# Mask of a windowed attention score: eight 32-query products in the score's own tiling instead of two 128-query products

## The chip, the cores and the metric

The kernel runs on one core of one Trainium2 chip. The metric is device time in microseconds (us) of one execution. Lower is better. The engines are TensorE (PE in the profile, with its weight loads as PEld), VectorE (DVE), ScalarE (ACT), GpSimd (POOL) and SyncE (SP), which issues the DMAs.

## The reference

The input is x of shape (4, 1024, 128). A bidirectional Mamba block comes first, then six layers of a small transformer, and the change lies in the attention of those layers. Cut to what matters:

```
for i in range(DEPTH):                       # 6 layers
    x = attn_layer(shift_tokens(x), Wqkv[i], q_scale[i], k_scale[i], Wo[i]) + x
    x = ffn_layer(shift_tokens(x), ...) + x

# local attention: 16 heads of 64, windows of w = 32 queries; the keys of a window
# are those of the window before it and its own, 64 in all
mask = (it < jb) | (it > jb + w) | (jb == -1)
sim  = einsum('bhwie,bhwje->bhwij', bq, bk2) * QK_SCALE
sim  = where(mask, -finfo.max, sim)
attn = softmax(sim, -1)
out  = einsum('bhwij,bhwje->bhwie', attn, bv2)
```

The mask depends only on the place of query and key in their window. It is the same for every head, every tile and every layer, but for the first window of a sequence, which has no window before it.

## The kernel before

The program has two parts. The Mamba part takes the first 1060 us or so, and the change does not touch it. The transformer part works through 4096 tokens in each of 6 layers: 32 tiles of 128 tokens a layer (192 tiles in all) for the attention, and chunks of 512 tokens (48 in all) for the feed-forward. Each engine runs a list of stages written out by hand (`PE_ORDER`, `ACT_ORDER`, `DVE_ORDER`, `POOL_ORDER`) that repeats once a chunk, with lags, so that stages of several tiles and chunks are in flight at a time. Engines meet through semaphores.

For one tile TensorE runs: `project0` and `project1` (line 1043, products of 512 columns in float32r), `head_turn0` to `head_turn3` (line 1054, transposes of q and k), `row_turn` (line 1065), `score` (lines 1078 and 1093), `mix` (line 1105, probabilities times rows), and `output` (line 1116, 16 products with the folded weights `w_vo`). Per chunk the feed-forward adds lines 1123, 1129, 1141 and 1154.

`score(tile)` waits until ScalarE has copied the turned heads and has read the scores of the tile before, and then fills two PSUM banks, one (`S + 0`) for the heads whose rows lie in partitions 0 to 63, the other (`S + 1`) for those in partitions 64 to 127:

- Line 1078 writes the mask, as a product: the stationary operand is `sight_rows` (33 rows by 128 queries, a one-hot row for each place in the window plus a row for the first window of a sequence), the moving operand is `sight_hidden` (33 rows by 512 columns: 8 heads of 64 keys, 0 or -1e30), both bf16. There is one such product a bank, with `start=True`.
- Line 1093 adds the scores on top: 8 pairs of heads, 4 windows and 2 halves make 64 products of 64 rows, 32 queries and 64 keys (32 keys in the first window of a sequence), in float32. Window `w` writes partitions 32w to 32w+31, half `h` reads rows 64h to 64h+63. So they use eight tiles of the array, each 64 rows by 32 columns.

In the trace a float32 product stands as two weight loads and two matmuls ("passes"), so the 64 products of line 1093 stand as x128; a bf16 product stands as one of each.

Behind `score`, VectorE takes the maxima of the two banks (`find_max`, line 1396), ScalarE the exponents (`exponent`, line 1246, 16 activations), VectorE the sums, and GpSimd scales the probabilities.

Of the kernel before, what the change touches and what calls it, by code (L numbers as in the profile page):

```python
# [651 lines left out]
DEPTH, HEADS, HEAD_DIM, WINDOW = 6, 16, 64, 32  # L652
# [6 lines left out]
SEQ_TILES = SEQ // P  # L659
# [3 lines left out]
WINDOWS = P // WINDOW  # L663
# [164 lines left out]
def transformer(nc, ctx, consts, xa, xb, resid, kept, kept_stored, hbm, out, stored):  # L828

    def sb(name, shape, dt=F32):  # L830
        return ctx.enter_context(nc.sbuf_tensor(name, shape, dt))
# [20 lines left out]
    sight_rows = sb("sight_rows", [P, 2, P], BF16)  # L852
    sight_hidden = sb("sight_hidden", [P, BANK], BF16)
# [22 lines left out]
    ps = ctx.enter_context(nc.psum_tensor("ps", [P, 8, BANK], F32))  # L876
    A, S, T = 0, 2, 4
# [22 lines left out]
    def after(eng, *producers):  # L900
        for name, k in producers:
            eng.wait_ge(done[name], k + 1)
# [20 lines left out]
    def place(tile):  # L923
        return tile // TILES, tile % TILES, tile % 2

    with nc.Block() as block:
# [63 lines left out]
        def _(pe):  # L990
# [77 lines left out]
            def score(tile):  # L1068
                l, t, odd = place(tile)
                after(pe, ("copy_heads0", tile), ("copy_heads1", tile), ("copy_heads2", tile), ("copy_heads3", tile))  # L1070
                if tile:
                    after(pe, ("exponent", tile - 1))
                else:
                    pe.wait_ge(const_loaded, 64)
                    pe.wait_ge(x_ready, CHUNKS)
                for h in range(2):
                    rows_h = slice(64 * h, 64 * h + WINDOW + 1)
                    pe.matmul(ps[:, S + h, :], sight_rows[rows_h, int(t % SEQ_TILES == 0), :], sight_hidden[rows_h, :],  # L1078
                              start=True, stop=False, skip_group_check=True)
                for a in range(PAIRS):  # L1080
                    for w in range(WINDOWS):
                        for h in range(2):
                            rows_h = slice(64 * h, 64 * h + 64)
                            own = k_t[rows_h, tile % K_RING, a, w * WINDOW:(w + 1) * WINDOW]
                            first = a * 2 * WINDOW
                            if w == 0 and t % SEQ_TILES == 0:
                                first, keys = first + WINDOW, own
                            elif w:
                                keys = k_t[rows_h, tile % K_RING, a, (w - 1) * WINDOW:(w + 1) * WINDOW]
                            else:  # L1090
                                back = k_t[rows_h, (tile - 1) % K_RING, a, P - WINDOW:P].offset
                                keys = bass.AP(own.tensor, back, [own.ap[0], (own.offset - back, 2), (1, WINDOW)])
                            last = pe.matmul(ps[w * WINDOW:(w + 1) * WINDOW, S + h, first:(a + 1) * 2 * WINDOW],  # L1093
                                             q_t[rows_h, odd, a, w * WINDOW:(w + 1) * WINDOW], keys, start=False, stop=True,
                                             skip_group_check=True)
                last.then_inc(done["score"], 1)
# [50 lines left out]
            def ff_output(chunk):  # L1147
# [5 lines left out]
                for k, (lo, m) in enumerate(HIDDEN_PARTS):  # L1153
                    last = pe.matmul(bank, w2[0:m, l % 2, k, :], hidden[k][:, :], start=k == 0, stop=k == 2)  # L1154
                last.then_inc(done["ff_output"], 1)

            stages = {"in_centre": in_centre, "in_variance": in_variance, **indexed("fold", fold, 2), **indexed("project", project, 2), **indexed("head_turn", head_turn, 4),
                      "row_turn": row_turn, "score": score, "mix": mix,
                      "output": output, "mean": mean, "variance": variance,
                      **indexed("gate", hidden_part("gate", HIDDEN), 3), **indexed("value", hidden_part("value", 0), 3),  # L1160
# [522 lines left out]
```

## Time and profile before

| | |
|---|---|
| median of 3 runs | 3925.72 us (3923.69 to 3927.97) |
| span of the profiled execution | 3921.5 us |
| median less that span | 4.2 us |
| TensorE busy, whole span | 3707.5 us, 95% |
| GpSimd, VectorE, ScalarE busy | 83%, 85%, 74% |
| transformer part | from about 1060 us to the end |
| share of TensorE in the chain that ended last | 68% |

The profile gives no time of its own for its execution besides the span, which runs from the first to the last instruction of the program; the runs are timed around the whole program, and their median stands 4.2 us above that span. "Chain" is the chain of work that ended last, followed back from the last instruction. "Busy" times of TensorE overlap from one matmul to the next, since the ends are modelled with the time that the result takes to leave the array; starts are the better guide.

### The profile page before, as it was taken

Reading aid. Unit: us, or ns where it says so; the run is one execution under the profiler, and the core shown is the slowest. Engines: PE = TensorE matmul, PEld = TensorE weight load, DVE = VectorE, ACT = ScalarE, POOL = GpSimd, SP = SyncE. Lnnn points to the kernel's source line nnn. Section 1 sums busy time; section 2 is a strip of 40 time slices with the busy share of each in tenths; the row PEclk is TensorE's granted clock in tenths of the full one; section 3 lists DMA queues with packets and bytes.
Section 4 is the critical chain, followed back from the end, with each engine's and each line's share of the span. In section 5 each row is a group of like instructions: output and inputs, shape, how many; then the busy total and the mean of one; then the engine's idle time right before and its main releaser. Section 6 shows DMA issues by size and latency. Waiting matters only on the chain.

```text
span 3921.5 us, 110568 instructions
## 1 busy us (share of the span) xinstructions
PE 3707.5 (95%) x43392; PEld 2518.5 (64%) x43392; DVE 3319.6 (85%) x3407; ACT 2915.4 (74%) x6890; POOL 3241.5 (83%) x2370
## 2 busy tenths in 40 slices
PE   7889989988789999999999999999999999999997
PEld 2333333333377777777777777777767777777775
DVE  4999999999688888888888887888878888788885
ACT  7555445553388887888888887888878888888885
POOL 3888888888698888888888888888888888888883
PEclk8999998998899999999999999999999999999999
DMA  1221222212100000000000000000000000000001
GB/s 68 73 76 70 76 71 75 76 71 83 50 16 2 16 3 2 17 2 16 3 6 13 2 16 2 6 13 3 16 2 6 13 2 16 2 6 2 2 3 44
DMA packets 31567, 102.12 MB, mean 26 GB/s; under 512 B 4676, under 2 KB 6600, under 8 KB 30928
## 3 DMA queue, kind: packets, MB, share of 16 engines
q1 hardware_dynamic: 31056, 95.05, 7.0%
q8 instruction: 352, 5.77, 0.6%
q14 instruction: 159, 1.30, 0.1%
HBM read 90.32 MB, written 4.72 MB: 24 GB/s over the span
## 4 chain that ended last, share of the span: by engine, by line
PE 68%; issue 2%; ACT 2%; DVE 0%; POOL 0%; POOLq 0%; ACTq 0%; DVEq 0%
PE ps L1116 17%; PE ps L1043 13%; PE ps L1105 9%; PE ps L1054 8%; PE ps L1093 7%; PE ps L1141 5%; PE ps L1154 3%; PE ps L1078 2%; PE ps L1065 1%; PE ps L1123 1%; PE ps L1129 1%; ACT prob L1246 0%; PE ps L1023 0%; ACT mixed L1255 0%; ACT w_qk L1175 0%
## 5 line engine op out<-in xcount | busy, mean ns | idle before, releaser
L1521 POOL TENSOR_TENSOR resid<-resid,sq 128x1024 f32<-128x1024 f32 x384 | 910.8, 2377 | 3.4 <-DVE sq L1376 2.9
L626 POOL TENSOR_TENSOR read<-state,c_row 128x1024 f32<-128x1024 f32 x256 | 719.8, 2831 | 153.9 <-DVE state L588 84.9
L1543 POOL TENSOR_TENSOR resid<-resid,rnorm 128x1024 f32<-128x1024 f32 x384 | 725.0, 1904 | 18.1 <-POOL rnorm L1535 0.4
L1116 PE MATMUL ps<-mixed,w_vo 128*128 128x128 f32 x6144 | 720.7, 276 | 3.0 <-ACT mixed L1255 2.8
L1116 PEld LDWEIGHTS ps<-mixed,w_vo 128*128 128x128 f32 x6144 | 711.5, 193 | 12.9 <-issue 4.6
L1043 PE MATMUL ps<-w_qk,xs_parts 128*128 128x512 f32 x2304 | 634.6, 411 | 35.4 <-issue 18.1
L1246 ACT ACTIVATE prob<-ps,stat 128x64 f32<-128x64 f32 x3072 | 653.5, 385 | 0.7 <-DVE stat L1396 0.5
L1376 DVE TENSOR_TENSOR sq<-ps,rope_l 128x1024 f32<-128x1024 f32 x384 | 462.4, 1204 | 101.5 <-ACT sq L1208 101.2
L393 PE MATMUL mamba_ps<-read,ident 128*128 128x512 f32 x1024 | 509.6, 638 | 15.4 <-POOL read L626 15.4
L1389 DVE TENSOR_TENSOR resid<-ps,rope_l 128x1024 f32<-128x1024 f32 x384 | 464.3, 1209 | 66.9 <-ACT sq L1208 59.7
L1043 PEld LDWEIGHTS ps<-w_qk,xs_parts 128*128 128x128 f32 x2304 | 412.4, 191 | 148.6 <-issue 73.8
L1550 POOL TENSOR_TENSOR prob<-prob,stat 128x1024 f32<-128x1024 f32 x192 | 366.1, 1907 | 165.3 <-DVE stat L1407 165.3
L1208 ACT ACTIVATE sq<-ps 128x1024 f32<-128x1024 f32 x384 | 395.7, 1030 | 141.3 <-PE ps L1043 111.8
L1255 ACT COPY mixed<-ps 128x512 f32<-128x512 f32 x768 | 399.5, 602 | 111.8 <-PE ps L1105 111.7
L522 ACT ACTIVATE decay<-dt,neg_a 128x1024 f32<-128x1024 f32 x256 | 280.4, 1143 | 268.1 <-DVE state L588 212.6
L1353 DVE TENSOR_REDUCE ssq<-sq 128x16 f32<-128x1024 f32 x384 | 465.7, 1213 | 6.1 <-ACT sq L1208 1.7
L1054 PE MATMUL ps<-ident,resid 128*128 128x128 f32 x3072 | 414.4, 275 | 13.7 <-ACT w_vo L1190 13.1
L588 DVE TENSOR_TENSOR_SCAN state<-decay,mamba_ps 128x1024 f32<-128x1024 f32 x176 | 396.3, 2274 | 3.7
L1054 PEld LDWEIGHTS ps<-ident,resid 128*128 128x128 f32 x3072 | 351.3, 141 | 74.6 <-issue 60.8
L1105 PE MATMUL ps<-prob_t,rows 32*128 32x512 f32 x3072 | 385.2, 613 | 4.1 <-DVE xb L1424 1.6
L393 PEld LDWEIGHTS mamba_ps<-read,ident 128*128 128x128 f32 x1024 | 196.9, 202 | 283.5 <-issue 247.1
L1230 ACT COPY q_t<-ps 128x512 f32<-128x512 f32 x384 | 230.9, 602 | 127.0 <-PE ps L1054 125.0
(138 smaller groups left out, 5676.8 us busy)
## 6 DMA issues: line engine op xcount, KB each, us to landing
c_row<-c_rows SPq DMA_DIRECT2D x128, 512.0 KB, 3.6
w_stage<-w_qk_hbm SPq DMA_DIRECT2D x12, 512.0 KB, 4.7
vo_stage<-w_v_hbm SPq DMA_DIRECT2D x6, 512.0 KB, 3.7
vo_stage<-w_o_hbm SPq DMA_DIRECT2D x6, 512.0 KB, 4.6
xn<-x_hbm SPq DMA_DIRECT2D x4, 512.0 KB, 6.6
kept<-resid SPq DMA_DIRECT2D x8, 256.0 KB, 4.4
resid<-kept SPq DMA_DIRECT2D x8, 256.0 KB, 4.0
out_hbm<-resid SPq DMA_DIRECT2D x8, 256.0 KB, 2.0
```

Of the source, the lines that this page charges most:

```text
L393: last = pe.matmul(y_ps[h][:, c, :], ident[:, :], read[:, h, g % 2, cols(c)], start=False, stop=n == LAST)
L626: pool.tensor_tensor(read[:, h, g % 2, :], state[:, h, g % 2, :], c_row[:, g % C_AHEAD, :], ALU.mult).then_inc(done[f"rd{h}"], 1)
L1043: last = pe.matmul(ps[:, A + c, :], xs_parts[:, odd, xpart, :], w_qk[:, wpart, cols], start=k == 0, stop=k == 2)
L1054: last = pe.transpose(bank[:, j * P:(j + 1) * P], qk[:, tile % 2, col:col + P], ident[:, :])
L1105: last = pe.matmul(banks[w], rows[rows_w, tile % 2, own, :], prob_t[rows_w, tile % 2, :, own, :], start=own == 0, stop=own == 1)
L1116: last = pe.matmul(bank[:, 0:P], w_vo[:, l % 2, head_at(place_h), :], mixed[:, odd, place_h, :], start=place_h == 0, stop=place_h == HEADS ...
L1246: last = act.activation(prob[:, tile % 2, place_h, :], score_ps[:, place_h, :], ACT.Exp, bias=stat[:, tile % 2, 0, place_h:place_h + 1])
L1353: dve.tensor_reduce(ssq[:, tile % 2, part * HEADS:(part + 1) * HEADS, 0], sq[:, 0, :].rearrange("p (h d) -> p h d", d=HEAD_DIM), AX_X, ALU ...
L1376: dve.tensor_tensor(sq[:, 1 + part, :].rearrange("p (h s d) -> p h s d", s=2, d=HEAD_DIM // 2), swapped, table(part, 1, tile).rearrange("p ...
L1389: dve.tensor_tensor(qk[:, tile % 2, part * INNER:(part + 1) * INNER].rearrange("p (h d) -> p h d", d=HEAD_DIM), heads_ps.rearrange("p (h d ...
L1521: pool.tensor_tensor(qk[:, tile % 2, cols], qk[:, tile % 2, cols], sq[:, 1 + part, :], ALU.add).then_inc(done[f"rotated{part}"], 1)
L1543: pool.tensor_tensor(heads, heads, norms, ALU.mult).then_inc(done[f"normed{part}"], 1)
```

## The change

Line 1078 becomes a loop over the four windows. Each product has the same moving operand (all 512 columns) but only 32 of the 128 queries as stationary operand, and it writes only its 32 partitions of the bank. The values written are the same.

```diff
                 for h in range(2):
                     rows_h = slice(64 * h, 64 * h + WINDOW + 1)
-                    pe.matmul(ps[:, S + h, :], sight_rows[rows_h, int(t % SEQ_TILES == 0), :], sight_hidden[rows_h, :],
-                              start=True, stop=False, skip_group_check=True)
+                    for w in range(WINDOWS):
+                        queries = slice(w * WINDOW, (w + 1) * WINDOW)
+                        pe.matmul(ps[queries, S + h, :], sight_rows[rows_h, int(t % SEQ_TILES == 0), queries], sight_hidden[rows_h, :],
+                                  start=True, stop=False, skip_group_check=True)
                 for a in range(PAIRS):
```

Everything else, the semaphores and the order of the stages among it, stays as it was. The two lines that come in move the score products from line 1093 to line 1095.

## Rows read from the trace of the kernel before

**Rows 1.** The page: busy time (share of the span) x instructions.

```profile
PE 3707.5 (95%) x43392; PEld 2518.5 (64%) x43392; DVE 3319.6 (85%) x3407; ACT 2915.4 (74%) x6890; POOL 3241.5 (83%) x2370
```

**Rows 2.** Busy us by engine (x instructions), granted TensorE clock, DMA, in stretches.

```profile
core 0: us, PE busy (x) PEld busy (x) DVE busy (x) ACT busy (x) POOL busy (x), PEclk, DMA share, GB/s
1100.00:1580.00 480.00, 468.13 (x7021) 362.51 (x7017) 401.02 (x469) 399.06 (x1069) 415.07 (x354) 0.99 0.03 9
...
2050.00:2510.00 460.00, 452.64 (x6840) 350.60 (x6842) 387.46 (x456) 384.42 (x1020) 395.29 (x337) 1.00 0.02 7
...
3430.00:3880.00 450.00, 445.11 (x6676) 343.20 (x6675) 372.97 (x442) 377.78 (x1015) 370.11 (x312) 1.00 0.03 8
```

**Rows 3.** TensorE's waits, 1060 us to the end: total us, times, longest.

```profile
PE ps L1043 <- issue: 18.1, 7, 3.6
PE ps L1054 <- ACT w_vo L1190: 13.1, 10, 1.3
...
PE ps L1093 <- issue: 3.7, 11, 0.6
```

**Rows 4.** The chain, 2018 to 2024.5 us: start us, us, what.

```profile
2018.41 1.41 PE ps L1043 x6
2019.82 1.93 PE ps L1105 x16
2021.75 0.32 PE ps L1078 x2
2022.07 1.41 PE ps L1093 x91
2023.48 0.37 PE ps L1065 x2
```

**Rows 5.** TensorE's weight loads in order of time, same stretch: start, us, what, [idle before].

```profile
2017.92 0.30 PEld L1116 LDWEIGHTS ps<-mixed,w_vo 128*128 128x128 f32 x2
2018.14 1.24 PEld L1043 LDWEIGHTS ps<-w_qk,xs_parts 128*128 128x128 f32 x6
2019.75 0.31 PEld L1105 LDWEIGHTS ps<-prob_t,rows 32*128 32x128 f32 x8 [0.37 <-issue]
...
2021.67 0.10 PEld L1078 LDWEIGHTS ps<-sight_hidden,sight_rows 33*128 33x128 bf16 x2 [0.76 <-issue]
2022.00 1.32 PEld L1093 LDWEIGHTS ps<-k_t,q_t 64*32 64x32 f32 x128 [0.23 <-issue]
2023.41 0.20 PEld L1065 LDWEIGHTS ps<-ident,xa 128*128 128x128 f32 x2
2023.58 0.90 PEld L1054 LDWEIGHTS ps<-ident,resid 128*128 128x128 f32 x8
2024.45 0.19 PEld L1043 LDWEIGHTS ps<-w_qk,xs_parts 128*128 128x128 f32 x1
```

**Rows 6.** The last matmul of line 1043 ahead of line 1105 there.

```profile
2019.42 0.40 PE L1043 MATMUL ps<-w_qk,xs_parts 128*128 128x512 f32 x1
```

**Rows 7.** The chain at 2014.84: start us, us, what.

```profile
2014.84 3.57 PE ps L1116 x32
```

**Rows 8.** Line 1093 alone, windows that all begin with one score stage.

```profile
core 0: us, PE busy (x) PEld busy (x), PEclk, DMA share, GB/s
2022.00:2022.06 0.06, 0.06 (x8) 0.06 (x14) 1.00 0.00 0
2022.00:2022.13 0.13, 0.13 (x16) 0.13 (x24) 1.00 0.00 0
2022.00:2022.19 0.19, 0.19 (x24) 0.19 (x32) 1.00 0.00 0
2022.00:2022.24 0.24, 0.24 (x32) 0.24 (x33) 1.00 0.00 0
```

**Rows 9.** The instructions of line 1078, whole trace.

```profile
L1078 PE MATMUL ps<-sight_hidden,sight_rows x384: 386/387/607, 1072.1 to 3863.4; 33*128 33x512 bf16 x192
```

**Rows 10.** TensorE in order of time around another score stage.

```profile
1279.82 0.39 PE L1078 MATMUL ps<-sight_hidden,sight_rows 33*128 33x512 bf16 x2
1280.14 1.30 PE L1093 MATMUL ps<-k_t,q_t 64*32 64x64 f32 x107
1282.03 0.42 PE L1093 MATMUL ps<-k_t,q_t 64*32 64x64 f32 x21 [0.60 <-issue]
```

**Rows 11.** The page: the DMA queue that brings TensorE's instructions.

```profile
q8 instruction: 352, 5.77, 0.6%
```

## The prediction

> **What bounds the kernel now.** I read the page first. TensorE is busy 95% of the span and no other engine is above 85% [rows 1]. [...]
>
> The chain then gives the price of the stage: mask 0.32 us, scores 1.41 us [rows 4]. There are 384 mask products, two to a stage, so 192 stages [rows 9]. The whole mask is 192 x 0.32 = 61 us. That is all that could be won.
>
> What are the 0.32 us made of? [...] The two masks start together (the matmuls of both are one row of 0.39 us, each lasting 0.387 [rows 9, 10]): they lie in different row halves of the array and run side by side. [...]
>
> [...] Where line 1116 gives way to 1043, and 1065 to 1054 to 1043, all in 128 by 128 tiling, the next loads follow with no idle time, though float32 and float32r change places [rows 5]. Where the shape of the tile changes, the queue of loads stands idle: 0.37 us ahead of line 1105, 0.76 ahead of 1078, 0.23 ahead of 1093. [...]
>
> **What the change does.** Before, the stage passes three such changes: into 64x128 for the mask, into 64x32 for the scores, out again. After, mask and scores share 64x32, so one of the three goes. The one ahead of the mask and the one behind the scores stay.
>
> *Removed*: about 0.10 us, 192 times, at most 20 us in all.
>
> *Added*: six more products, six weight loads and six matmuls. The first eight passes of a score stage, on eight different tiles, all start within 0.06 us, so at most 0.008 us from one to the next; I take 0.007 [rows 8]. [...] So all eight tiles stream at once at full rate, each with its own moving data, four of them in each row half. Eight masks should thus take the time of one plus a stagger of 7 x 0.007 = 0.05 us. [...]
>
> *New stage.* [...] I take **0.085**, with 0.06 and 0.105 as bounds.
>
> *Where it is lost.* Some score stages run out of instructions. At 1280.14 the scores run to 107 passes and then TensorE idles 0.60 us with nothing to wait for [rows 10]. Instructions come in 352 transfers of 5.77 MB together, 16 KB each [rows 11]; 5.77 MB over the 86,784 loads and matmuls [rows 1] is 64 to 66 bytes each, so one transfer holds about 256, and one mask and score stage uses 260 in 1.7 us. It is the only stretch so dense. Such a stage ends when its transfer comes, and a saving ahead of it is lost. Eleven stages show idle time [rows 3]; since a modelled end hides gaps up to some 0.2 us, I take 25 (an estimate). The change raises the 260 to 272, which makes a stall slightly likelier, but it also shifts where the transfers' borders fall among the stages. I book nothing for that and plus or minus 4 us on the range.
>
> *Sum.* (192 - 25) x 0.085 = 14.2 us. Of this I take 95%, since the waits at layer borders [rows 3] are set by other engines and will take back a little: 13.5 us. The span goes from 3921.5 to 3908.0 and, with the 4.2 us between span and median, the median to **3912**. The other engines carry no new work; `find_max` and what follows start earlier by the same 0.085 us a tile, 0.6% of a tile's 14.9 us (some 2860 us of the transformer over 192 tiles), far inside their slack.
>
> **Rivals.**
>
> *The gain is eaten (no change).* If six more products cost more than 0.05 us before the first score can start, say because a bf16 mask and a float32 score share the tiling but the array is still emptied between them, then the stage is 0.32 + 6 x 0.007 = 0.36 us, +0.04, and the time 3925.7 + 8 = 3934. For it: no row shows bf16 and float32 following each other in one tiling. Against: float32r and float32 do, without a gap. A milder form, a partial drain or more instruction stalls, takes 6 to 14 us off the gain and lands at 3918 to 3926.
>
> *The instruction supply sets the stage's end (slower).* After the first 32 passes the stage slows: 96 passes in 1.41 - 0.24 - 0.14 (the last streaming and drain) = 1.03 us, 0.021 us a product instead of 0.013. If this is the rate at which products reach the array and the reserve of 32 passes isn't refilled while the masks stream, six more products cost 6 x 0.021 = 0.13 us, against 0.085 saved: +0.045 us a stage, +9 us, 3934. It decides from the point where fewer than about 24 passes are ready when the first score starts. Against it: ahead of most masks stands line 1105 with 16 passes in 1.93 us [rows 4], so the reserve has ample time to fill, and the masks' own 0.21 us of streaming give time for 10 products.
>
> *Column tiles of one row half take turns (much slower).* The change issues the four masks of half 0 one after the other, then those of half 1. If a load cannot enter a row half in which a matmul streams, four masks take 4 x 0.21 us: +0.64 - 0.11 = +0.53 us a stage, +102 us, 4028. Against it: eight passes in 0.06 us can't be had if the four in a half take turns (that would be 0.21 us) [rows 8]. [...]
>
> **Chances.** A measurement of this kernel tells 0.2% (8 us) from no change. Forecast (drain gone, gain of 8 to 20 us): 0.74. Eaten to within 8 us either way: 0.15. Slower by over 8 us: 0.11, of it 0.07 for the supply or a drain that stays with added stalls, 0.04 for taking turns. The range: the upper gain, 192 x 0.105 = 20 us, with 2 to 3 us of scatter and of luck in the stalls, gives 3903; on the other side I go to 3925, no gain at all, which leaves out the slower cases.
>
> **What would show it.** Right: the first weight load of line 1095 comes 0.21 to 0.29 us after the first mask load (0.32 before) with next to no idle time ahead of it in the loads' queue; the chain has about 0.24 us for the mask line; the 1.41 us of the scores stay or shrink to 1.38; the eight masks start within 0.05 us. Wrong: 0.36 us from first mask load to first score (the drain stays), a mask stage near 0.9 us (turns), scores longer than 1.45 us or many more waits "issue" at the score line (supply). A TensorE that is busy clearly less than 98% of the transformer part would mean that the saved time turned into a wait.

## The result: 0.45% slower, where 0.35% faster was forecast

The changed kernel takes 3945.83 us (median of 4 runs, 3934.49 to 3950.76) against 3926.84 us before (4 runs, 3923.69 to 3928.83). The ratio is 1.0045 with a 95% interval of 1.0027 to 1.0064. The forecast was 3912 us in a range of 3903 to 3925. The four runs spread over 16 us, where the four of before spread over 5; but 19 other runs of the kernel before, taken beside runs 5 to 7 below, go from 3914.60 to 3933.39 us, so the spread is no mark of the change. The profiled execution is the fastest of the four, with a span of 3932.7 us, 11.2 us above that of before.

The page of the changed kernel, busy times and the queue of TensorE's instructions, against [rows 1, 11]:

```profile
PE 3685.6 (94%) x44544; PEld 2523.7 (64%) x44544; DVE 3321.2 (84%) x3407; ACT 2916.5 (74%) x6890; POOL 3244.5 (83%) x2370
...
q8 instruction: 361, 5.91, 0.6%
```

TensorE is busy 22 us less than before, in a span that is 11 us longer. So the products got cheaper, as forecast, and TensorE now waits. Both halves can be seen. First the weight loads around an ordinary stage of the changed kernel, to be held against [rows 5]:

```profile
2051.04 0.11 PEld L1080 LDWEIGHTS ps<-sight_hidden,sight_rows 33*32 33x32 bf16 x8 [0.76 <-issue]
2051.06 1.50 PEld L1095 LDWEIGHTS ps<-k_t,q_t 64*32 64x32 f32 x128
2052.65 0.42 PEld L1054 LDWEIGHTS ps<-ident,resid 128*128 128x128 f32 x4
```

and the matmuls of the same stage:

```profile
2051.04 0.41 PE L1080 MATMUL ps<-sight_hidden,sight_rows 33*32 33x512 bf16 x8
2051.26 1.46 PE L1095 MATMUL ps<-k_t,q_t 64*32 64x64 f32 x128
2052.66 0.66 PE L1054 MATMUL ps<-ident,resid 128*128 128x128 f32 x4
```

The loads of the scores follow those of the mask after 0.02 us, with no idle time: the drain (the idle time of the loads where the tiling changes, 0.23 us ahead of line 1093 in [rows 5]) is gone, between bf16 and float32 too. The first score matmul starts 0.22 us after the mask (0.32 before), and the next stage begins after 2052.65 - 2051.04 = 1.61 us instead of 2023.41 - 2021.67 = 1.74. Over all 192 stages the median from the first mask load to the first load of the next stage went from 1.734 to 1.618 us. That is 0.116 us saved a tile, 192 x 0.116 = 22 us, more than I had asked for.

Now TensorE's waits, 1060 us to the end, to be held against [rows 3]:

```profile
PE ps L1095 <- issue: 27.2, 35, 1.7
PE ps L1043 <- issue: 19.5, 9, 3.6
PE ps L1054 <- ACT w_vo L1192: 13.1, 10, 1.3
```

The score line stood idle for 3.7 us in eleven places before. Now it is 27.2 us in 35 places, with nothing to wait for that the profile shows, and the longest is 1.7 us. The other rows moved by less than 2 us. One such place, TensorE in order of time:

```profile
2150.38 2.35 PE L1054 MATMUL ps<-ident,resid 128*128 128x128 f32 x20
2152.66 0.41 PE L1080 MATMUL ps<-sight_hidden,sight_rows 33*32 33x512 bf16 x8
2152.88 1.31 PE L1095 MATMUL ps<-k_t,q_t 64*32 64x64 f32 x111
2155.94 0.35 PE L1095 MATMUL ps<-k_t,q_t 64*32 64x64 f32 x17 [1.75 <-issue]
```

and the same stretch by windows (PE, PEld, DVE, ACT, POOL busy, clock, DMA share, GB/s):

```profile
2152.88:2153.40 0.52, 0.52 (x63) 0.52 (x51) 0.52 (x1) 0.52 (x2) 0.52 (x1) 1.00 0.00 0
2153.40:2154.42 1.02, 0.79 (x79) 0.63 (x65) 1.02 (x2) 0.44 (x1) 1.02 (x1) 1.00 0.06 16
2154.42:2155.94 1.52, 0.00 (x0) 0.00 (x0) 1.52 (x4) 1.07 (x3) 1.11 (x3) 1.00 0.00 0
```

The only DMA is one transfer of the instruction queue at the start of the second window (16 GB/s over 1.02 us is 16 KB). It begins when less than half of the 128 score passes have been issued (63 matmuls stand in the first window, eight masks among them), and 2.5 us later the last 17 passes come. TensorE ran out of instructions: that is a reading so far, and a count below bears it out.

How many instructions come with a transfer can be counted in the traces. A float32 product stands there as two loads and two matmuls (the 64 score products of a tile as 128 and 128), every other product or transpose as one of each (the twelve float32r products of a tile as 12 and 12, its 16 head transposes as 16 and 16), and a wait that stands alone as one instruction. Before, 86,784 loads and matmuls and 3481 instructions that only wait or drain make 90,265 of TensorE; changed, it is 89,088 and again 3481, so 92,569. All ten traces, the eight runs below among them:

| kernel | TensorE's instructions | divided by 256 | transfers on q8 |
|---|---|---|---|
| before, runs 2 and 3 | 90,265 | 352.6 | 352 |
| changed, runs 1 and 4 | 92,569 | 361.6 | 361 |
| runs 5 and 8 | 90,193 | 352.3 | 352 |
| run 6 | 90,321 | 352.8 | 353 |
| run 7 | 87,889 | 343.3 | 343 |

The change brings 2304 instructions and nine transfers: 256 to each. The bytes say the same: 5.77 MB over 90,265 instructions is 64 bytes each (66 over the loads and matmuls alone), and 352 transfers of 16 KB hold 256 of those each. The crossing shown above cost 1.75 us.

The places can be counted too. I numbered TensorE's instructions in the order of the trace (from 0, behind the drain that stands first) and took each step of over 0.15 us between the starts of two neighbouring passes inside a score stage (the median step is 0.01 us). There are 21 in the trace before and 40 in the changed one, and in all 61 the late pass is number 192 or 193 counted modulo 256. (I take the offset from 0 to mean that the first block begins ahead of the first instruction in the trace.) In the eight runs below 188 of 189 such steps stand at the same two numbers. So these stalls are the borders of the transfers.

That suggested the theory of the experiments. A chunk of four tiles held 1786 instructions before, six short of seven transfers (1792). So the borders between transfers moved by only six instructions from one chunk to the next, and they stayed where they did little harm: a few longer turns at the changes of layer take the drift back, and the score stages behind 20 transposes (class 2 below) all have their border, as the places just counted show it, 21 to 161 instructions behind their first mask. Six more products a tile make it 1834, 42 more than seven transfers, and now the borders wander through all the stages.

### The profile page after: what moved, and what is told of

Same layout as the page of the kernel before. It is cut to its first block, busy times and chain, and to the rows that moved or that the text cites. A ratio compares the mean times of both kernels' runs of the same rounds, so it can differ in the third digit from the quotient of the medians.

```text
span 3932.7 us, 112872 instructions
## 1 busy us (share of the span) xinstructions
PE 3685.6 (94%) x44544; PEld 2523.7 (64%) x44544; DVE 3321.2 (84%) x3407; ACT 2916.5 (74%) x6890; POOL 3244.5 (83%) x2370
## 4 chain that ended last, share of the span: by engine, by line
PE 67%; issue 3%; POOL 2%; ACT 1%; DVE 0%; POOLq 0%; DVEq 0%; ACTq 0%
PE ps L1118 17%; PE ps L1043 13%; PE ps L1107 9%; PE ps L1054 8%; PE ps L1095 6%; PE ps L1143 5%; PE ps L1156 3%; PE ps L1080 2%; PE ps L1065 1%; PE ps L1131 1%; PE ps L1125 1%; POOL resid L1523 1%; POOL resid L1545 0%; PE ps L1023 0%; ACT prob L1248 0%
## 5 line engine op out<-in xcount | busy, mean ns | idle before, releaser
L522 ACT ACTIVATE decay<-dt,neg_a 128x1024 f32<-128x1024 f32 x256 | 280.4, 1143 | 268.7 <-DVE state L588 213.2
```

## Experiments

I call **A** the theory that the place of the borders decides, and **B** the plain rival that the new mask and score stage (272 instructions, shorter) is itself too dense. (A score stage has 260 or more instructions, so a border falls into every one. What can differ is how far into the stage.) The four score stages of a chunk differ in what stands ahead of them: three follow `mix` (16 passes in 1.9 us), one follows 20 transposes (2.35 us for 40 instructions), as in the stall above. I call that one class 2.

All expectations were written before the runs. The verdicts rest on the time against the kernel before, on the row of the waits for instructions at the score line, and on the time by which score stages overrun: from the start of the first score pass to that of the last, against the median of the same trace, where it is over 0.1 us more. The row shows less than the overrun, since the modelled ends hide a part (a score matmul lasts 0.224 us in the mean, the next one starts 0.010 us after it in the median). By overrun the kernel before loses 9.8 us in 24 stages and the changed kernel 36.3 us in 41.

### 1. The kernel before, with waits that do nothing

```diff
                                      start=place_h == 0, stop=place_h == HEADS - 1)
                 last.then_inc(done["output"], 1)
+                for _ in range(24):
+                    pe.wait_ge(const_loaded, 64)
```

(In the trace these 24 stand as 12 instructions a tile: those that only wait go from 3478 to 5782, 12 x 192 more.)

> The kernel before with nothing added but 12 instructions a tile that do nothing: waits on a semaphore that was reached long ago, issued behind the 16 products of the output stage, where TensorE has 3.57 us of work queued. A chunk of four tiles then holds 1834 instructions of TensorE instead of 1786, as in the changed kernel, while the mask (two products, 64x128) and its drain stay. Theory A (the borders of the 256-instruction transfers now fall where the score stages are, whatever the instructions are): score stages stall about as often as in the changed kernel, 40 or more of 192 by over 0.1 us, and the time is 3926 + 10 to 30 = 3936 to 3956 us. Theory B (it is the mask stage itself that is too dense, 272 instructions and shorter): nothing changes in the score stages and the time is 3926 to 3930 us.

Measured: 3949.09 us (3941.11 to 3955.16), ratio 1.0061 (1.0041 to 1.0081). The wait row of its score line:

```profile
PE ps L1093 <- issue: 18.7, 26, 1.6
```

The old mask, the old drain, the old score stage, and 12 empty instructions a tile, put where TensorE has 3.57 us of work in hand: the loss is as large as that of the change. 26 places show idle time; by the starts in the trace 39 stages overrun, by 27.0 us in sum, where 40 or more had been expected. The time is where A put it. B had it at 3926 to 3930 and is out as the main cause. That the 12 instructions cost time merely by being there is answered by run 8, where the same 12 cost none that shows.

### 2. The changed kernel with three score products less

```diff
                         for h in range(2):
+                            if a == PAIRS - 1 and 2 * w + h in (3, 5, 7):
+                                continue
                             rows_h = slice(64 * h, 64 * h + 64)
```

> The changed kernel with three of the 64 score products of each tile left out (their scores are missing in the output), so that a tile and a chunk hold as many instructions as before (443 to 450, 1786) and the drain between mask and scores is gone. Score stages: 61 products are 0.06 us shorter (12 us over all). Theory A: stalls fall back to those of the kernel before (some 10 us in all), the 0.117 us a tile that the undisturbed stages of the changed kernel show are won: 3926 - 22 - 12 = 3892 us. Theory B (a shorter mask and score stage outruns its instructions whatever the count): stalls stay near 36 us, 3915 to 3920 us.

Measured: 3902.79 us (3900.33 to 3911.51), ratio 0.9948 (0.9930 to 0.9966). Idle for instructions at the score line:

```profile
PE ps L1097 <- issue: 11.0, 23, 1.1
```

Faster by 0.5% with the count back at 1786, though by 11 us less than A had it: the stalls fell from 27.2 to 11.0 us, not to the 3.7 of before. By overrun it is 20.1 us in 36 stages against 9.8 in 24, with the borders at the same places as before. So B has a share of its own: the shorter stage stalls more often at the same borders, here for some 10 us. (The three products gave 0.04 us a stage, 1.618 to 1.580 us in the median, so 7 us and not 12.)

### 3. The mask of window 0 alone, in the new tiling

```diff
-                    for w in range(WINDOWS):
+                    for w in range(1):
...
-                                             q_t[rows_h, odd, a, w * WINDOW:(w + 1) * WINDOW], keys, start=False, stop=True,
+                                             q_t[rows_h, odd, a, w * WINDOW:(w + 1) * WINDOW], keys, start=a == 0 and w > 0, stop=True,
```

> The changed kernel with the mask products of window 0 alone, two instead of eight, in the 64x32 tiling; windows 1 to 3 go unmasked and begin with their first score product. As many instructions as before, drain gone, all 64 score products there. Theory A: 3926 - 20 to 25 = about 3903 us with stalls near 10 us. Theory B: stalls of 20 us or more in the score stages, 3912 us or more. If the drain were not what was saved, 3926 or more.

Measured: 3904.84 us (3903.55 to 3909.33), ratio 0.9952 (0.9934 to 0.9970).

```profile
PE ps L1095 <- issue: 7.5, 19, 1.2
```

As to time this is near the prediction's kernel without its side effect: as many instructions as before, all 64 scores, no drain. It leaves out the mask of windows 1 to 3. It wins 21 us and keeps the waits at 7.5 us (by overrun 12.9 us in 26 stages). So the drain is worth what the trace of the changed kernel shows. Six masks more beside the first two cost nearly nothing: the stages of this run and of the changed kernel have the same median of 1.62 us from first mask load to next stage.

### 4. The kernel before with three score products issued twice

```diff
-                            last = pe.matmul(ps[w * WINDOW:(w + 1) * WINDOW, S + h, first:(a + 1) * 2 * WINDOW],
...
+                            for _ in range(2 if a == PAIRS - 1 and 2 * w + h in (3, 5, 7) else 1):
+                                last = pe.matmul(ps[w * WINDOW:(w + 1) * WINDOW, S + h, first:(a + 1) * 2 * WINDOW],
...
```

> The kernel before with three score products of each tile issued twice (their scores count double in the output): 12 more instructions a tile in the densest stretch, 1834 a chunk, the old mask and its drain. The three products cost 0.06 us a tile, 12 us. Theory A: stalls as in the changed kernel, another 10 to 30 us: 3948 to 3968 us. If the stalls came from the new form of the mask and not from the count: 3938 us.

Measured: 3974.96 us (3968.55 to 3980.10), ratio 1.0127 (1.0109 to 1.0146).

```profile
PE ps L1094 <- issue: 18.0, 24, 1.7
```

Above even A's range by 7 us. The expectation had the price of the products wrong: issued twice, the three cost 0.148 us a stage and not 0.06 (the median from first mask load to next stage is 1.882 us, 1.734 before), which is 28 of the 49 us. The overrun of the score stages is 28.8 us in 42 stages, 19 more than before. Together that is 47. The stalls don't come from the mask's new form.

### 5. The changed kernel, complete, with fewer waits

The traces show each engine working through its list in order: the 6890 instructions of ScalarE, the 3407 of VectorE and the 2370 of GpSimd follow one another in the same order in all ten. So a wait for a stage of ScalarE implies every earlier one of its list. I let TensorE wait for the latest only, and never twice; its instructions that only wait fall from 3478 to 1102:

```diff
     def after(eng, *producers):
+        if eng is nc.tensor:
+            for e, i, (name, k) in pe_after(*producers):
+                eng.wait_ge(done[name], k + 1)
+                reached[e] = i
+            return
         for name, k in producers:
             eng.wait_ge(done[name], k + 1)
...
+    PLACE = {x: (e, i) for e, seq in enumerate((PE_SEQ, ACT_SEQ, DVE_SEQ, POOL_SEQ)) for i, x in enumerate(seq)}
+    reached = {}
+    def pe_after(*producers):
+        last = {}
+        for x in producers:
+            e, i = PLACE[x]
+            if i > max(reached.get(e, -1), last.get(e, (-1, None))[0]):
+                last[e] = (i, x)
+        return [(e, i, x) for e, (i, x) in last.items()]
...
     def ff_added(eng, chunk):
+        if eng is nc.tensor:
+            if chunk > reached.get("ff", -1):
+                eng.wait_ge(x_ready, chunk + 1)
+                reached["ff"] = chunk
+            return
```

> The changed kernel, complete, without the waits of TensorE that an earlier or later wait on the same engine's list already implies (an engine works its list in order, so the last of four copies implies the other three). That takes about 50 waiting instructions out of each chunk: 1784 to 1785 instead of 1834, close to seven transfers of 256 (1792), as the kernel before with 1786. The score stages behind 20 transposes (class 2 of 4, the ones that stalled for over a microsecond in the changed kernel) then begin 52 to 152 instructions behind a border all the way. Theory A (place of the borders): none of those 48 stages stalls, stalls of 8 to 16 us in all, time 3926 - 22 + 0 to 6 = about 3906 us. Theory B (density of the stage): stalls near 36 us as in the changed kernel, 3935 us or more.

Measured: 3889.82 us (3883.42 to 3895.67), ratio 0.9913 (0.9887 to 0.9940). Its page, and its wait row:

```profile
PE 3673.2 (95%) x44544; PEld 2519.6 (65%) x44544; DVE 3319.1 (85%) x3407; ACT 2911.4 (75%) x6890; POOL 3240.0 (83%) x2370
...
q8 instruction: 352, 5.77, 0.6%
```

```profile
PE ps L1116 <- issue: 0.9, 1, 0.9
```

The same products as in the changed kernel, 56 us faster than it and 0.87% faster than the kernel before. The stalls are gone to 0.9 us, below those of the kernel before. By overrun it is 2.7 us in nine stages, 7 us less than before. This is better than A had it (3906), by 16 us, so something beside the place of the borders is at work too.

### 6. The same, shifted by half a transfer

```diff
             for name, k in PE_SEQ:
                 stages[name](k)
+                if name == "output" and k < 16:
+                    for _ in range(16):
+                        pe.wait_ge(const_loaded, 64)
```

> The same kernel with 8 do-nothing instructions behind each of the first 16 output stages, 128 in all and none after: from the fifth chunk on every tile has the same instructions as in the run beside it, only half a transfer further on. Class 2 then begins 180 to 253 instructions behind a border. Theory A: most of some 40 such stages stall by 0.5 to 2 us each, 20 to 50 us more than without the shift: 3926 to 3956 us. Theory B and every theory in which counts or densities matter and places don't: the same time as without the shift, within 6 us.

Measured: 3936.87 us (3921.63 to 3942.74), ratio 1.0024 (1.0010 to 1.0037).

```profile
PE ps L1116 <- issue: 27.3, 32, 1.3
```

A class 2 stage in it:

```profile
2030.98 2.35 PE L1075 MATMUL ps<-ident,resid 128*128 128x128 f32 x20
2033.26 0.41 PE L1101 MATMUL ps<-sight_hidden,sight_rows 33*32 33x512 bf16 x8
2033.49 1.30 PE L1116 MATMUL ps<-k_t,q_t 64*32 64x64 f32 x109
2035.65 0.41 PE L1116 MATMUL ps<-k_t,q_t 64*32 64x64 f32 x19 [0.86 <-issue]
```

This is the cleanest of the pairs: from the 17th tile on the two programs are instruction for instruction the same, and the one that stands 128 instructions further on is 47 us slower, with 27.3 us of visible idle time at the score line against 0.9. In run 5 such a stage has its 128 passes in one row of 1.46 us. By overrun it is 36.1 us against 2.7, and 34.0 of it in class 2. No count and no density can do that.

### 7. The kernel before, complete, with fewer waits

The edit of run 5, in the kernel before.

> The kernel before, complete, without the same implied waits: 1736 to 1737 instructions a chunk instead of 1786, with nothing else changed. TensorE has less to issue. Theory A: 1736 is 56 short of seven transfers, so the score stages again begin everywhere between two borders, stalls grow as in the changed kernel: 3936 to 3950 us, slower than before with fewer instructions. Theory B (fewer instructions, less dense): 3926 us or less.

Measured: 3916.92 us (3904.04 to 3922.07), ratio 0.9978 (0.9964 to 0.9992).

```profile
PE ps L1114 <- issue: 7.3, 11, 2.1
```

A's expectation failed here. With the borders wandering by some 55 instructions a chunk the visible stalls did double, to 7.3 us with one of 2.1, but not fivefold, and the time fell by 9 us. By overrun it is 11.1 us in 14 stages, against 9.8 in 24: class 2 went from none to 6.6 us in nine stages, and the other classes from 9.8 to 4.5 us. Taking waits away is a gain of its own. A wait that stands alone takes TensorE's sequencer 0.051 us in the trace (the median of the 3478 before, and of the 5782 of run 1, where 2304 wait for nothing), and there were some 66 a chunk, 17 in this run. That TensorE's sequencer runs further ahead of the array with fewer of them, and that the next transfer is then asked for sooner, is my reading, and no run shows it. The table below shows that the stages behind `mix` stall less often with fewer waits; no run separates that from the time of the waits themselves.

### 8. The kernel before, fewer waits, padded to the count of run 5

The edit of run 7 and the do-nothing waits of run 1 together.

> The kernel before, complete, without the implied waits, and with 12 do-nothing instructions a tile behind the output stage, so that its tiles and chunks hold the same number of TensorE instructions as the fast version of the changed kernel (447, 447, 444, 449; 1784 a chunk), while two mask products in the old tiling and the drain stay. The stages behind 20 transposes begin 16 to 116 instructions behind a border, out of harm's way. Theory A: next to no stalls, so this differs from that version only by the drain, 192 x 0.117 = 22.5 us: 3890 + 22 = about 3912 us, faster than the same kernel without the 12 added instructions (3917 us). If the gain of the fast version came from the fewer waits alone and not from the tiling of the mask: 3890 to 3896 us. If adding instructions can only cost: over 3917 us.

Measured: 3910.42 us (3897.29 to 3920.24), ratio 0.9963 (0.9948 to 0.9978).

```profile
PE ps L1114 <- issue: 3.6, 6, 1.4
```

Twelve more empty instructions a tile than run 7, and the waits for instructions halve (7.3 to 3.6 us). The medians fall by 6.5 us too, but the intervals of runs 7 and 8 overlap, so of the time I only say that it did not rise. Class 2 has no stall, where run 7 had nine stages over by 6.6 us, and A's expectation of about 3912 us is met. Against run 5, which has the same counts of instructions per tile, it is 20.6 us slower, near the 22.5 us that the drain alone should cost.

**All ten traces together.** A score stage counts here as *late* when its last border comes 170 or more instructions behind its first mask, and as stalled when one step between its passes is over 0.15 us.

| kernel | class 2: stalled of late | others: stalled of late |
|---|---|---|
| before | 0 of 0 | 21 of 67 |
| changed | 12 of 20 | 28 of 55 |
| 1, before, 12 empty instructions a tile | 9 of 15 | 26 of 48 |
| 2, changed, 3 products less | 0 of 0 | 33 of 67 |
| 3, mask of window 0 alone | 0 of 0 | 25 of 67 |
| 4, before, 3 products twice | 12 of 20 | 22 of 55 |
| 5, changed, fewer waits | 0 of 0 | 6 of 77 |
| 6, run 5 shifted by 128 | 31 of 40 | 3 of 39 |
| 7, before, fewer waits | 8 of 17 | 5 of 50 |
| 8, run 7 padded | 0 of 4 | 9 of 62 |

None of the other 1217 stages stalled: a border in the first 170 instructions of the stage was harmless each time. A late one is a risk, and two things set how large. Class 2 stalls in 72 of 116 cases, with and without the spared waits alike. The others stall in 155 of 359 cases with all waits and in 23 of 228 with fewer. That is the second thing at work in run 5: it has no late border in class 2, as the kernel before, and late borders elsewhere rarely hurt it.

## Why the prediction was wrong

**What bounds the kernel** held. TensorE's list sets the time. In the kernel before it is busy 452.64 of 460 us (98%) at a granted clock of 1.00, and GpSimd, the next, 395.29 (86%, so a slack of 14%) [rows 2]. Run 3 takes 0.12 us a tile out of it and the program gets 21 us shorter (22 expected of that figure).

**The drain** held, and was undersized. I took 0.085 us a tile with 0.105 as the upper bound; the stage got 0.116 us shorter. No run shows the terms behind that figure: 0.21 us for the streaming of 512 columns (which the sums of the rivals use too), the 0.11 us left of the mask's 0.32, 0.027 us for a first weight load, 0.10 us for a change of tiling. The traces show this in their place: the 512-column passes of line 1043 start 0.230 us apart in the median, 0.224 at the least; the first score load starts 0.322 us behind the first mask load in the kernel before and 0.027 us in the changed one; and the stage with one change of tiling less is 0.116 us shorter, 0.115 in run 3. By the medians of the starts, 0.093 of it lie ahead of the first score (0.227 us behind the first mask, 0.320 before) and 0.020 in the scores (1.245 us from the first pass to the last, 1.265 before). The stagger of the masks was too dear in my sum: the eight matmuls start within 0.41 - 0.387 = 0.02 us, not 0.05. Two of my signs missed although the mechanism held. The first score load comes 0.02 us behind the first mask load, not 0.21 to 0.29: the loads run ahead of the matmuls, of which the first score comes 0.22 us behind the mask. And the chain splits the stage in another way than I had said:

```profile
2051.11 0.34 PE ps L1080 x8
2051.45 1.28 PE ps L1095 x84
```

I had 0.24 for the mask line and 1.38 to 1.41 for the scores. The sum of both, 1.62, is what got shorter (1.73 in [rows 4]).

**Eight tiles stream at once**: held. All 1536 mask matmuls have a median of 0.387 us as the 384 before, and eight of them are one row of 0.41 us. The rival in which the four masks of a half take turns (4028 us) is out, and so is the one in which the array empties between bf16 and float32, by the 0.02 us between their loads. [rows 8] were the right guide: eight more passes of 64 columns start about every 0.06 us there, and a float32 pass of 128 columns takes 3.57 / 32 = 0.112 us [rows 7], so one of 64 should take some 0.056 (an estimate from that row). Weight loads go on here while matmuls of their own row group stream: the eight matmuls start within 0.02 us of each other and last 0.387 us each, and the four masks of one row group, with their loads, are inside that row of 0.41 us.

**The failed step is "Where it is lost".** I had the right thing in hand: the stall of [rows 10], 16 KB to a transfer, about 256 instructions, which the counts of all ten traces bear out. Then I wrote that the change shifts where the borders fall, and "I book nothing for that and plus or minus 4 us on the range". It was worth 23.5 us in visible waits alone (3.7 to 27.2), and that ate the whole gain. The mistake was to take the border's place as luck, evenly spread before and after. It was not: 1786 is 7 x 256 - 6, and in the kernel before no class 2 stage ever met a late border. By the starts of the trace, none of its 48 class 2 stages runs over the usual 1.27 us; in the changed kernel 13 of 48 run over their usual 1.24, by 18 us in sum, and in run 1 it is 10 of 48, by 12 us. A division of 1786 and 1834 by 256 would have shown ahead of the run that the borders would leave their places, though not what that costs. The estimate of 25 disturbed stages in the kernel before was sound: 24 overrun.

**The rival "the instruction supply sets the stage's end"** was right about the resource and the sign, and wrong about the mechanism. It priced six products at 0.021 us in every stage (a price that the trace before has: the first 32 passes start within 0.238 us, 0.015 us a product, and the other 96 within 1.027, 0.021 a product) and looked at whether the reserve would refill. Every undisturbed stage shows that it does: from the first score pass to the last the median is 1.245 us, with six more products ahead of it, and was 1.265. The loss sits in 35 places of up to 1.7 us. I had given it 0.07, together with a drain that stays, and 3934 us; the kernel took 12 us more than that. The signs that I had given for this rival came, many more waits "issue" at the score line and a TensorE busy less than 98% of the transformer part (446.80 of 460 us from 2050 us on, 452.64 before).

**The sum** closes when the starts are added up. In the profiled execution 22 us were won in the undisturbed length of the stage, the overrun of the score stages grew by 26.5 us (9.8 to 36.3; 23.5 of it is visible as waits), and the span grew by 11.2. The mean time from the first mask load to the next stage's first load, over the starts of all 192 stages, rose from 1.813 to 1.843 us, so 5.6 of the 11.2 us are in these stages, net of the gain. Outside them, by the starts of the matmuls, `mix` takes 7.0 us more, the head transposes 4.8, the projections 2.2 and line 1023 1.0, while `output` takes 3.0 us less, line 1143 2.9 less, and all that lies ahead of the first mask, where nothing was changed, 3.5 less. How much of `mix` and the transposes is borders too, I did not trace. The part ahead of the first mask is scatter: in the ten profiled executions it ends between 1062.3 and 1075.8 us. From the first mask to the end the changed kernel is 14.6 us slower (2849.4 to 2864.0), run 1 27.6 us slower and run 6 45.6 us slower than run 5. Why the other three executions of the changed kernel are 7 to 16 us slower than the profiled one is open. The time that a transfer takes may vary from one execution to the next and be a reason, but no run tests it.

## What to carry to other kernels

When TensorE is the bound and its products are small, count its instructions and its transfers in the trace. Here a float32 product is four instructions (64 score products, 128 loads and 128 matmuls), any other two (float32r and transposes among them: twelve and 16 a tile, with as many loads and matmuls), and a wait that stands alone one; and 2304 more instructions came in nine more transfers, 256 each. So I divide the count of one turn of the loop by 256. The 1786 of the kernel before are six short of seven transfers, and its borders nearly stayed put: 21 of its 192 score stages stalled. At 1834, 42 more than seven transfers, 40 stalled in the changed kernel, and an edit that had made the stage 0.116 us shorter (22 us) made the program 0.45% slower. That the borders stay is for better or worse: with 128 instructions more ahead of it the turn of run 5 (3889.82 us) took 3936.87. So after an edit that changes the count by a few, look for idle time "issue" in the middle of a dense stage anywhere in the loop (27.2 us here, up to 1.7 at a time), and for how far into that stage the border falls. Take out waits that the order of an engine already implies: with that the same change went from 0.45% slower to 0.87% faster, and its turn came back to 1784 instructions. Instructions that do nothing, put where the queue is full, can set the length of the turn; in run 8 they cost no time that shows, and that they win any is not beyond doubt.

## What the runs showed of the hardware

- One change of the tile's shape on TensorE less a tile made the stage 0.116 us shorter in the changed kernel and 0.115 us in run 3. Between bf16 and float32 within one tiling no such time shows: 0.02 us from the first mask load to the first score load (0.027 in the median), 0.322 before, across the change of shape.
- Eight bf16 products of 512 columns on eight tiles of 64x32 are one row of 0.41 us, where one lasts 0.387 us; the first score follows 0.22 us behind the first of them.
- TensorE's instructions come in transfers of 256 (90,265 in 352, 92,569 in 361). In a score stage with its border behind the 170th instruction TensorE stood still for up to 1.75 us in the profiled execution of the changed kernel, 2.1 us in run 7. Of the 250 steps of over 0.15 us between score passes in ten traces, 249 stand at number 192 or 193 modulo 256, and TensorE goes on 2.1 to 3.7 us (median 2.5) after the start of the last transfer.
- A border in the first 170 instructions of a score stage never stalled it (1217 stages); a later one did in 250 of 703.
- A wait that stands alone takes TensorE's sequencer 0.051 us, the median in each of the ten traces.
- Moving the same instructions by 128 places cost 47 us of 3890 (run 5 against run 6).
